# Keys of each head zero-padded by transfer, and the causal mask of the row maxima added on VectorE

### Which function is being tuned?

```python
def _L0_attn_ref(x, W_qkv, b_qkv, W_out, b_out):
    B, L, D, H = (4, 256, 128, 16)
    DK = D // H
    Bx, Lx, Dx = x.shape
    qkv = x @ W_qkv + b_qkv
    q, k, v = jnp.split(qkv, 3, axis=-1)
    ...
    scores = jnp.einsum('bhqd,bhkd->bhqk', q, k) / np.sqrt(DK)
    causal = jnp.tril(jnp.ones((Lx, Lx), dtype=bool))
    scores = jnp.where(causal[None, None], scores, -jnp.inf)
    attn = jax.nn.softmax(scores, axis=-1)
    out = jnp.einsum('bhqk,bhkd->bhqd', attn, v)
    out = out.transpose(0, 2, 1, 3).reshape(Bx, Lx, Dx)
    return out @ W_out + b_out

h = _layernorm(x, axis=-1) * (1 + ca) + sa
x = x + ga * _L0_attn_ref(h, L0_attn_W_qkv, L0_attn_b_qkv, L0_attn_W_out, L0_attn_b_out)
h = _layernorm(x, axis=-1) * (1 + cb) + sb
x = x + gb * _L0_ffn_ref(h, L0_ffn_gate_w, L0_ffn_w1, L0_ffn_w2, L0_ffn_w3)
```

### What was edited?

The first phase stores each batch's query and key parts to DRAM in an order by head: 24 rows per head (high, low, high of the keys; high, high, low of the queries). The attention phase loads them per unit, three units ahead: q_pack at rows 0 to 95, and each head's 24 key rows into its own place of a k_own that was zeroed once, with four constant rows at 96 to 99 that take the negated maxima. Both passes multiply q_pack with k_own in fp32r; the bf16 copies, q_own, k_pack and the mask product are gone. VectorE adds the mask and takes the maximum in one tensor_tensor_reduce per head and query tile, and ScalarE writes the negated maxima to q_pack in place. The diff, cut to its core:

```diff
+
+def load_unit(sp, io, keep, g, u):
+
+    q_pack, k_own = keep["q_pack"], keep["k_own"]
+    sp.dma_start(q_pack[0:ROWS, g, :].bitcast(F32), io["q_packs"][bass.ds(u * ROWS, ROWS), :]).then_inc(keep["q_in"][g], 16)
+    for j in range(HG):
+        rows = slice(PARTS * DK * j, PARTS * DK * (j + 1))
+        sp.dma_start(k_own[rows, g, j, :].bitcast(F32),
+                     io["k_packs"][bass.ds(u * ROWS + PARTS * DK * j, PARTS * DK), :]).then_inc(keep["k_in"][g], 16)
+
+
+def store_part(queue, packs, b, part, rows, packed):
+
+    place = packs[G * ROWS * b:G * ROWS * (b + 1), :].rearrange("(h s d) n -> h s d n", s=PARTS, d=DK)
+    queue.dma_start(place[:, part, :, :], rows).then_inc(packed, 16)
...
         @block.gpsimd
...
-            nc.gpsimd.memset(keep["q_own"][:].bitcast(F32), 0.0)
-            nc.gpsimd.memset(keep["q_pack"][:].bitcast(F32), 0.0)
+            v_aug, k_own, row_max = keep["v_aug"], keep["k_own"], keep["row_max"]
             for part, value in ((slice(0, DK), 0.0), (slice(DK, 2 * DK), 1.0), (slice(2 * DK, 32), 0.0)):
                 nc.gpsimd.memset(v_aug[:, :, :, :, part].rearrange("p a t j d -> p (a t j) d"), value)
-            nc.gpsimd.memset(keep["k_pack"][:], 0.0).then_inc(zeroed, 1)
-            pool.wait_ge(set_in, 32)
+            nc.gpsimd.memset(keep["q_pack"][:].bitcast(F32), 0.0)
+            nc.gpsimd.memset(row_max[:].bitcast(F32), 0.0)
+            nc.gpsimd.memset(k_own[:].bitcast(F32), 0.0).then_inc(zeroed, 1)
             pool.wait_ge(zeroed, 1)
-            nc.gpsimd.tensor_scalar(keep["k_pack"][:].rearrange("p a n -> p (a n)"),
-                                    keep["k_pack"][:].rearrange("p a n -> p (a n)"), one_rows[:], None, ALU.add)
-            with pool.Fori(0, NB) as b:
-                pool.wait_ge(hi_done, b * 2 + 1)
-                nc.gpsimd.tensor_copy(q_bf[:, bass.ds(b * L, L)], q_hi[:, bass.ds(b * L, L)])
+            pool.wait_ge(w_in, 48)
+            for j in range(HG):
+                for g in range(G):
+                    last = nc.gpsimd.tensor_copy(k_own[ROWS:128, g, j, :],
+                                                 ident[ROWS:128, ROWS + j:ROWS + j + 1].broadcast_to([128 - ROWS, L]))
+            last.then_inc(k_own_done, 1)
+            for b in range(NB):
+                cols = slice(b * L, (b + 1) * L)
+                pool.wait_ge(hi_done, 2 * b + 2)
+                store_part(pool, io["k_packs"], b, 0, k_hi[:, cols], k_packed[min(b, 1)])
+                store_part(pool, io["k_packs"], b, 2, k_hi[:, cols], k_packed[min(b, 1)])
+                pool.wait_ge(lo_done, b + 1)
+                store_part(pool, io["k_packs"], b, 1, k_lo[:, cols], k_packed[min(b, 1)])
 
...
+            for b in range(NB):
+                cols = slice(b * L, (b + 1) * L)
+                sp.wait_ge(hi_done, 2 * b + 1)
+                store_part(sp, io["q_packs"], b, 0, q_hi[:, cols], q_packed[min(b, 1)])
+                store_part(sp, io["q_packs"], b, 1, q_hi[:, cols], q_packed[min(b, 1)])
+                sp.wait_ge(lo_done, b + 1)
+                store_part(sp, io["q_packs"], b, 2, q_lo[:, cols], q_packed[min(b, 1)])
+            sp.wait_ge(k_own_done, 1)
+            sp.wait_ge(q_packed[0], 16 * PARTS)
+            sp.wait_ge(k_packed[0], 16 * PARTS)
+            for g in range(G - 1):
+                load_unit(sp, io, keep, g, g)
 
         @block.scalar
...
                     modulate(b + 2)
-                act.wait_ge(hi_done, 2 * b + 2)
...
-                for slot, piece in ((1, q_hi), (2, q_hi), (3, q_lo)):
-                    sp.dma_start(q_pack[S_ROW * slot:S_ROW * (slot + 1), par, :].bitcast(F32), piece[src, cols])\
-                        .then_inc(q_in[par], 16)
-
-            def load_max(g):
-                sp.dma_start(q_pack[0:S_ROW:DK, g % 2, :].bitcast(F32), neg_max[:, g % 2, :]).then_inc(q_in[g % 2], 16)
+            sp.dma_start(above[:, L - 128:L], io["above"]).then_inc(const_in, 16)
 
             def send_sums(b, g, u):
                 sp.dma_start(sums[bass.ds(u * 128, 128), :], out_T[:, g % 2, :]).then_inc(sums_out[g % 2], 16)
 
-            load(0, 0)
-            sp.wait_ge(neg_done, 1)
-            load_max(0)
-
             def slot(b, g, u):
-                if ahead(u, 1):
+                if ahead(u, 3):
                     if not first(u, 1):
                         sp.wait_ge(c_done, u * 2)
-                    load(*where(b, g, 1))
-                    sp.wait_ge(neg_done, u + 2)
-                    load_max((g + 1) % G)
+                    if isinstance(u, int) and u == 1:
+                        for packed in (keep["q_packed"][1], keep["k_packed"][1]):
+                            sp.wait_ge(packed, 16 * PARTS * (NB - 1))
+                    load_unit(sp, io, keep, (g + 3) % G, u + 3)
                 if not first(u, 1):
                     sp.wait_ge(o_copied, u)
                     send_sums(*where(b, g, -1), u - 1)
...
         def _(dve):
-            def own_queries(b, g):
-
-                for j in range(HG):
-                    own_head(b, g, j)
-
-            def own_head(b, g, j):
-                rows = slice(S_ROW * g, S_ROW * (g + 1))
-                nc.vector.tensor_scalar(q_own[rows, g, j, :], q_bf[rows, bass.ds(b * L, L)],
-                                        head_mask[rows, j:j + 1], None, ALU.mult).then_inc(q_own_done, 1)
+            def maxima(v, par):
 
 
                 for f, parts in enumerate(FILLS):
-                    if next_own and f in OWN_AT:
-                        own_head(*next_own, OWN_AT.index(f))
                     dve.wait_ge(fill_done, v * NF + f + 1)
-                    bank = max_ps[bank_of_fill(v, par, f)]
-                    if len(parts) == 2 and parts[1][1] == 1:
-                        last = nc.vector.reduce_max(row_max[:, par, 1, parts[0][0]:parts[0][0] + 2],
-                                                    bank[:].rearrange("p (j n) -> p j n", j=2), AX.X)
-                    else:
-                        for j, i, c in parts:
-                            last = nc.vector.reduce_max(row_max[:, par, i, j:j + 1],
-                                                        bank[:, c:c + 128 * (i + 1)], AX.X)
+                    dve.sem_inc(filled, 1)
+                    at = bank_of_fill(v, par, f)
+                    bank = max_ps[at]
+                    for j, i, c in parts:
+                        n = 128 * (i + 1)
+                        last = nc.vector.tensor_tensor_reduce(unused[:, at, c:c + n], bank[:, c:c + n], above[:, L - n:L], 1.0, -LOWEST,
+                                                              ALU.add, ALU.max, row_max[:, par, i, ROWS + j:ROWS + j + 1])
                     last.then_inc(red_done, 1)
 
-            nc.vector.tensor_copy(ident_bf[:], ident[:]).then_inc(const_cast, 1)
-            own_queries(0, 0)
+            nc.vector.memset(above[:, 0:L - 128], 0.0)
+            nc.vector.tensor_copy(ident_r[:], ident[:]).then_inc(const_cast, 1)
+            dve.wait_ge(const_cast, 1)
             dve.wait_ge(const_in, 16)
-            nc.vector.tensor_copy(above[:], above_f[:]).then_inc(const_cast, 1)
-            maxima(0, 0, (0, 1))
-            maxima(1, 1, (0, 2))
+            maxima(0, 0)
+            maxima(1, 1)
 
             def slot(b, g, u):
                 if ahead(u, 2):
                     dve.wait_ge(max_T_done, u + 1)
-                    maxima(u + 2, g % 2, where(b, g, 3) if ahead(u, 3) else None)
+                    maxima(u + 2, g % 2)
 
             batches(dve, slot)
             dve.wait_ge(den_in, 16)
...
         @block.tensor
         def _(pe):
-            pe.wait_ge(const_cast, 2)
             def fill(bv, gv, v, f):
 
                 if f == 0:
-                    pe.wait_ge(q_own_done, v * HG + HG)
+                    pe.wait_ge(q_in[gv], bv * 16 + 16)
+                    pe.wait_ge(k_in[gv], bv * 64 + 64)
                 if not (isinstance(v, int) and v == 0 and f < 2) and not (f == 0):
                     pe.wait_ge(red_done, v * NF + f - 1)
                 if f == 1 and not (isinstance(v, int) and v == 0):
                     pe.wait_ge(neg_done, v)
                 bank = max_ps[bank_of_fill(v, gv % 2, f)]
                 for j, i, c in FILLS[f]:
-                    nc.tensor.matmul(bank[:, c:c + 128 * (i + 1)], q_own[:, gv, j, i * 128:(i + 1) * 128],
-                                     k_bf[:, bass.ds(bv * L, 128 * (i + 1))], start=True, stop=False)
-                    last = nc.tensor.matmul(bank[:, c + 128 * i:c + 128 * (i + 1)], ident_bf[:], above[:],
-                                            start=False, stop=True)
+                    last = nc.tensor.matmul(bank[:, c:c + 128 * (i + 1)], q_pack[0:ROWS, gv, i * 128:(i + 1) * 128],
+                                            k_own[0:ROWS, gv, j, 0:128 * (i + 1)], start=True, stop=True)
                 last.then_inc(fill_done, 1)
 
             def transpose_max(v, par, bank):
 
```

(107 more changed lines are left out.)

3 lines of the change are left out of this document (removed).

### Where does the old version spend its time?

How to read it: one execution, slowest core, us unless ns; L and a number is a source line. 1 busy time by engine, 2 the same in 40 slices (tenths; PEclk the granted TensorE clock), 3 DMA queues, 4 the chain that set the end, 5 groups by cost and what they waited for, 6 DMA issues and landing times. The chain is left out here.

```text
span 770.6 us, 15723 instructions
## 1 busy us (share of the span) xinstructions
PE 612.9 (80%) x4488; PEld 444.1 (58%) x4489; DVE 573.2 (74%) x1283; ACT 426.2 (55%) x765; POOL 404.0 (52%) x592
## 2 busy tenths in 40 slices
PE   3778899999999999999965444048999999999910
PEld 2444555555555555555554433037888888888810
DVE  5967888888888888888517997984666666666687
ACT  2653677777777777777821233124555555555532
POOL 5120455555555555555627544356666666666435
PEclk9985999999999999999987555578999999999965
DMA  5010122222222222222278910001111111111165
GB/s 144 0 26 21 46 67 66 69 69 63 62 69 69 69 69 69 69 68 71 60 196 220 329 57 30 0 0 42 49 46 46 44 44 46 46 45 46 34 180 158
DMA packets 50886, 55.94 MB, mean 73 GB/s; under 512 B 7456, under 2 KB 32544, under 8 KB 50848
## 3 DMA queue, kind: packets, MB, share of 16 engines
q1 hardware_dynamic: 45168, 44.91, 20.6%
q0 software_dynamic: 4672, 9.45, 4.5%
q10 hardware_dynamic: 1008, 1.11, 0.6%
HBM read 25.04 MB, written 17.56 MB: 55 GB/s over the span
## 5 line engine op out<-in xcount | busy, mean ns | idle before, releaser
L450 DVE TENSOR_REDUCE b_row_max<-b_max_ps 128x1 f32<-128x512 f32 (+2 forms) x384 | 175.1, 508 | 48.9 <-PE b_max_ps L486 43.6
L642 POOL TENSOR_SCALAR_AFFINE_SELECT b_probs<-b_probs 128x256 f32<-128x256 f32 (+1 forms) x320 | 109.2, 369 | 160.3 <-ACT b_probs L596 160.0
L596 ACT ACTIVATE b_probs<-b_ab_ps 128x1024 f32<-128x1024 f32 x128 | 128.8, 1020 | 27.4 <-PE b_ab_ps L509 27.3
L484 PE MATMUL b_max_ps<-k_bf,q_own 128*128 (+4 forms) x512 | 127.6, 315 | 9.6 <-DVE b_above L457 4.3
L484 PEld LDWEIGHTS b_max_ps<-k_bf,q_own 128*128 128x128 bf16 x512 | 50.4, 98 | 91.3 <-DVE b_row_max L450 52.2
L1220 POOL DMA_INDIRECT y_rows<-d_y,dst x72 | 70.9, 985 | 55.5 <-DVE d_y L1387 55.5
L486 PE MATMUL b_max_ps<-b_above,b_ident_bf 128*128 128x128 bf16 x512 | 97.2, 226 | 0.0
L509 PE MATMUL b_ab_ps<-q_pack,b_k_own 128*128 128x512 f32 (+2 forms) x384 | 92.8, 350 | 1.0 <-POOL b_k_own L636 0.4
L1373 DVE TENSOR_TENSOR d_g<-d_silu,d_ps 128x512 f32<-128x512 f32 x72 | 49.5, 688 | 53.7 <-ACT d_silu L1321 36.9
L531 PE MATMUL b_o_ps<-b_probs,v_aug 128*32 128x512 f32 (+3 forms) x1024 | 87.6, 441 | 2.4 <-POOL b_probs L642 2.4
L1214 POOL DMA_INDIRECT d_h<-h_rows,src x72 | 69.7, 969 | 31.7 <-issue 21.5
(11 more groups left out here) (200 smaller groups left out, 1255.9 us busy)
## 6 DMA issues: line engine op xcount, KB each, us to landing
sums<-out_T SPq DMA_DIRECT2D x32, 256.0 KB, 2.0
k_pack<-k_hi SPq DMA_DIRECT2D x64, 64.0 KB, 2.0
q_pack<-q_hi SPq DMA_DIRECT2D x64, 64.0 KB
w_lo<-in_w_T SPq DMA_DIRECT2D x4, 1024.0 KB, 8.9
d_y_both<-y_rows SPq DMA_DIRECT2D x8, 512.0 KB, 7.2
a_x<-in_x SPq DMA_DIRECT2D x4, 512.0 KB, 8.2
k_pack<-k_lo SPq DMA_DIRECT2D x32, 64.0 KB, 1.9
q_pack<-q_lo SPq DMA_DIRECT2D x32, 64.0 KB
```

What stands on the lines that cost most here:

```text
L450: last = nc.vector.reduce_max(row_max[:, par, i, j:j + 1], bank[:, c:c + 128 * (i + 1)], AX.X)
L484: nc.tensor.matmul(bank[:, c:c + 128 * (i + 1)], q_own[:, gv, j, i * 128:(i + 1) * 128], k_bf[:, bass.ds(bv * L, 128 * (i + 1))], start=Tr ...
L596: nc.scalar.activation(probs[:, par, pair, 1024 * j:1024 * (j + 1)], ab_ps[:, 1024 * j:1024 * (j + 1)], ACT.Exp, scale=scale).then_inc(exp ...
L642: nc.gpsimd.affine_select(out=p, in_=p, pattern=pattern, compare_op=ALU.is_ge, fill=0.0, base=0, channel_multiplier=-1).then_inc(masked, 1)
```

### How long did it take before?

| what | us |
|---|---|
| median of 3 runs (lowest to highest) | 771.47 (767.74 to 774.65) |
| the profiled execution: its own time / its span | 772.35 / 770.6 |
| busy: PE / PEld / DVE / ACT / POOL | 612.9 / 444.1 / 573.2 / 426.2 / 404.0 |
| attention, from the first fill of maxima to the route phase | about 52 to 388 |
| row maxima on DVE, L450 (384 instructions) | 175.1 |
| q_own on DVE, L434 (128) | 53.8 |
| k_own on POOL, L636 (64) | 65.9 |
| products of the maxima on PE, L484 / their mask, L486 (512 each) | 127.6 / 97.2 |
| mean of a DVE tensor_tensor of 128x512 from PSUM, L1373 | 0.688 |
| mean of a DVE tensor_reduce of 128x512 from PSUM | 0.692 |

### What was expected?

VectorE was taken to decide: a unit is its maxima work plus the turn between units. +0.2 us per unit, 6 us in all, and about 5 us at the start less 2 us or more, gave 778 us, between 752 and 806.

### Faster or slower?

The kernel now needs 3.7% more time.

The changed kernel takes 801.12 us (median of 4 runs, 799.62 to 802.76) beside 773.06 us before (767.74 to 775.20): a ratio of 1.0374, 95% interval 1.0313 to 1.0435. The profiled execution has a span of 797.9 us against 770.6, so 27.3 us more.

What follows compares the result with a forecast made beforehand.

Steps and rivals of the forecast that it cites:

- five loads at 0.58 us: Start of attention: the first unit waits for five loads issued at 0.58 us each plus their landing, about 5 us.
- may add to it: Start of attention: stores ahead in the queues may lengthen the first unit's wait for its loads; no size given.
- The 2 us that the missing transfer of the negated maxima was to return: Start of attention: no longer transferring the negated maxima returns 2 us or more of the about 5 us for loads.
- +0.2 us per unit: Steady attention: net of VectorE's +0.5 us and about 0.3 us given back by shorter fills and freer engines; 6 us in all.
- +0.5 us: VectorE per unit, net: about 1.3 us gained without q_own pieces, against split paired maxima and 1.6 us for second outputs.
- 0.1 us for each second output: VectorE, steady attention: allowance for each of 16 single maxima beside the elementwise output, 1.6 us per unit; the deciding term.
- TensorE about even: TensorE, steady attention: loses the mask products and loads wider weights, which about cancel.
- The strongest case for the other side: Second output free, VectorE freed of over 1 us per unit, unit about 9.2 us, kernel 750 us; faster by over 1%: 0.31.

### Why was the prediction right on the time, and where it was wrong?

The forecast was slower, 778 us between 752 and 806. It is slower, at 801.12 us, inside the range but near its upper end; the predicted loss was 5 us and the measured one is 28, and the reasons were largely others. That the range held owes more to its width than to the mechanism.

**The main cause is the start of attention, 16.8 of the 27.3 us by which the spans differ.** The first fill of the maxima moved from 52.3 to 69.1 us. The prediction had this term: five loads at 0.58 us and their landing, about 5 us, with the stores ahead only as something that "may add to it". This is the step that failed: attention does not wait for the first unit's five loads, but for all that SyncE has to issue in the first phase. The change stores 12.6 MB of query and key parts in the first phase. From 30 to 60 us the DMA engines were full at 334 GB/s, a store took SyncE 1.5 to 1.7 us to issue instead of 0.54, and behind the 24 stores, the last issued at 60.2 us, it issued 15 loads for three units; the attention phase began on all engines only when SyncE was through, at 68 us, although the last part was computed at 51.6 us. With the query stores of all batches but the first issued in the attention phase, the kernel took 790.7 us; with the key stores moved as well, 786.7 us, with the first fill at 52.4 us and the same bytes stored and loaded. So 14.5 us of the loss are the place of the stores, not the number of bytes.

**The 2 us that the missing transfer of the negated maxima was to return did not come.** From the first fill to the first scores both kernels take 19.2 us. Nothing waited for that transfer before: in both kernels TensorE runs the fills of two units first, and goes from the last of them to the first scores without a wait.

**The steady part had the right size by luck.** Predicted were +0.2 us per unit; measured are +0.24 (9.95 to 10.19 us), 6.4 us over 27 units. The prediction took VectorE as what decides and gave it +0.5 us, with 0.1 us for each second output. VectorE's work in fact fell, from 8.4 to 7.1 us per unit (168.07 and 139.43 us busy in 200): the second output is an accumulator read of 83 ns that overlaps its neighbours, and with plain maxima in its place a unit was only 0.21 us shorter, 13 ns for each of 16. The time that VectorE saved became waiting for TensorE: 58 us in 200 where it had been 27, by the table of waits of the two kernels.

**"TensorE about even" was wrong, and in the steady part it was the term that mattered.** TensorE's busy time rose from 9.55 to 9.85 us per unit (192.04 and 193.38 us in 200) and that of its weight loads from 5.77 to 6.21 us (115.92 and 121.96), although the mask products were gone. The products of the maxima now load fp32 weights, 188 ns for 128 columns where bf16 takes 97, and each transpose of the maxima loads 128 columns of weights (190 ns) where the four that hold maxima take 85, and took 83 before the change. With the products read as bf16 a unit took 0.38 us less and the kernel 789.4 us; with narrow transposes 0.24 us less and 791.9 us; both together, with the stores moved, 0.63 us less and 768.7 us, 0.5% faster than before the change. So the unit's +0.24 us is a balance: without wide transposes and fp32 products the change would have shortened it by 0.40 us, to 9.55, and these two add 0.63 us. The edits shorten the loads by 1.9 us per unit; that a third of it shows because these loads stand in the turn between units and before the fills that VectorE waits for is argued, and reading the products as bf16 also narrowed what streams through them.

**The strongest case for the other side** was that a free second output would bring a unit to 9.2 us and the kernel to 750. The second output was nearly free, and the unit did not shorten: the condition was met and the consequence failed, because VectorE was only one half of a loop whose other half got longer.

**Not predicted, and smaller.** From the first scores to the first store of sums the changed kernel takes 2.2 us more, at the end of attention 2.6 us more. In the former stretch TensorE is at 1.2 GHz (half clock) until 106.8 us, 18 of the 22 us, where before the change it was so for some 7 of 20; no run isolates what this costs. For the latter no run isolates the cause. Freeing ScalarE (148 to 126 us in 200) and GpSimd (109 to 65) gave nothing that can be seen.

### What carries over to other kernels?

When a change sends data through DRAM, count the bytes against the time in which they must leave, and ask which engine's program must be through before the next phase starts: stores issued by an engine that the phase waits for are on the path even if nobody needs their data yet. The same holds behind the seam: with the products read as bf16, narrow transposes and all stores moved, TensorE stood 4.5 us for a load that SyncE could issue only behind 21 stores. When two engines hand banks back and forth, the unit is the sum along the loop, and taking work off one of them moves nothing if the other's turn grows; look at its short instructions with wide weights first.

### What did the runs show of the hardware that was not expected?

- Moving the key stores out of GpSimd's last instructions of the phase ended the phase 5.9 us earlier (51.7 instead of 57.6 us), although GpSimd had issued its last store at 52.7 us. That store lands at about 56 us; what ends the phase 1.3 us and more later is not in any row.
- TensorE's granted clock stays at half (1.2 GHz) long after work has resumed. In the kernel before it first came back to full at 75.3 us, fell to half from 78.8 to 82.2 us and then stayed at full; in the changed kernel it came back at 106.8 us and with all stores moved at 95.4 us. That is some 23, 38 and 43 us after the first fill; with all stores moved TensorE is over 80% busy in most of that time. Why these differ was not tested. The granted clock with all stores moved (columns: stretch, TensorE busy with count, clock, DMA share, GB/s):

```profile
85.00:90.00 5.00, 5.00 (x20) 0.50 0.74 223
90.00:95.00 5.00, 5.00 (x21) 0.50 0.22 77
95.00:100.00 5.00, 4.94 (x42) 0.96 0.14 54
```

- A bf16 view of every second element of an fp32 buffer is loaded as weights in 97 ns, as fast as the packed bf16 weights of the kernel before (97 ns).
